# Graph attention aggregate: part of the row sums moves from TensorE to GpSimd, the rest is packed four to a set

**Profiler page.** One profiled execution on the slowest core, in us unless ns is written; L12 is line 12 of the kernel. 1 busy time (PEld: TensorE's weight loads), 2 busy tenths in 40 slices (PEclk: granted clock), 3 DMA queues, 4 the chain that ended last, 5 costly groups with the idle time before them and its releaser, 6 DMA issues. The chain is left out here.

```text
span 3668.7 us, 49039 instructions
## 1 busy us (share of the span) xinstructions
PE 3477.2 (95%) x19180; PEld 1308.0 (36%) x19180; DVE 2047.8 (56%) x2587; ACT 1557.0 (42%) x1705; POOL 192.6 (5%) x245
## 2 busy tenths in 40 slices
PE   5888999999999999999685999999999999999998
PEld 2443555555555555554232222222222222222222
DVE  5882223323233232232577777777777777777776
ACT  2331111111111111111234666666666666666665
POOL 1220000000000000000232000000000000000000
PEclk8999999999999999999897999999999999999999
DMA  2222221221222222220211333333333332333332
GB/s 80 73 67 92 64 64 63 66 66 63 68 64 63 66 66 63 65 67 17 63 49 55 87 92 84 89 92 92 93 94 92 96 94 81 92 92 92 92 94 63
DMA packets 117313, 276.35 MB, mean 75 GB/s; under 512 B 9856, under 2 KB 9856, under 8 KB 117184
## 3 DMA queue, kind: packets, MB, share of 16 engines
q1 hardware_dynamic: 104816, 232.29, 21.3%
q0 software_dynamic: 12368, 42.21, 3.5%
HBM read 249.30 MB, written 25.17 MB: 75 GB/s over the span
## 5 line engine op out<-in xcount | busy, mean ns | idle before, releaser
L958 DVE SCALAR_TENSOR_TENSOR w_w<-w_adj,w_w 128x2048 f32<-128x2048 f32 x512 | 1167.5, 2290 | 286.8 <-ACT w_w L929 281.5
L929 ACT ACTIVATE w_w<-w_psD,neg_unit 128x1024 f32<-128x1024 f32 x1024 | 1085.7, 1112 | 556.8 <-PE w_psD L1019 556.8
L1040 PE MATMUL w_psO<-w_w,feats 128*64 128x512 f32 x4096 | 993.1, 606 | 0.0
L589 PE MATMUL a_psS<-hT_hi,a_gT 128*128 128x512 f16 x2048 | 651.6, 380 | 11.1 <-DMA a_gT<-g_dram 11.1
L623 ACT ACTIVATE a_pT_hi<-a_psT 128x512 f16<-128x512 f32 x256 | 152.6, 597 | 1036.0 <-PE a_psT L580 1036.0
L1031 PE MATMUL w_psR<-w_w,w_ones 128*32 128x512 f32 x4096 | 546.4, 605 | 0.0
L1040 PEld LDWEIGHTS w_psO<-w_w,feats 128*64 128x64 f32 x4096 | 248.6, 136 | 723.3 <-issue 710.7
L656 DVE CUSTOM_DVE_ANT_0 a_scores<-a_psS,a_adj,a_row_scale 128x512 f32<-128x512 f32 x256 | 192.2, 751 | 353.5 <-PE a_psS L589 340.8
L589 PE MATMUL a_psS<-hT_lo,a_gT 128*128 128x512 f16 x1024 | 389.2, 380 | 0.0
L600 PE MATMUL a_psU<-v_hi,a_pT_lo 128*128 128x512 f16 x1024 | 388.1, 379 | 0.0
L600 PE MATMUL a_psU<-v_lo,a_pT_hi 128*128 128x512 f16 x1024 | 388.1, 379 | 0.0
(11 more groups left out here) (162 smaller groups left out, 1849.1 us busy)
## 6 DMA issues: line engine op xcount, KB each, us to landing
w_adj<-adjT SPq DMA_DIRECT2D x256, 512.0 KB, 3.7
a_adj<-adj SPq DMA_DIRECT2D x128, 512.0 KB, 3.7
q_xin<-x SPq DMA_DIRECT2D x32, 256.0 KB, 2.6
g_dram<-q_gT POOLq DMA_DIRECT2D x32, 256.0 KB, 2.3
a_gT<-g_dram SPq DMA_DIRECT2D x32, 256.0 KB, 3.9
a_x_in<-x POOLq DMA_DIRECT2D x32, 256.0 KB, 3.0
x_dram<-a_x_out POOLq DMA_DIRECT2D x32, 256.0 KB, 2.3
g_xin<-x_dram SPq DMA_DIRECT2D x32, 256.0 KB, 2.6
```

What stands on the lines that cost most here:

```text
L589: mm = pe.matmul(psS[c % 2][:, :], gT[:, b.parity, g, t * P:(t + 1) * P], res[hT][:, t, c * TPC:(c + 1) * TPC, :], start=(i == 0), stop=(i ...
L929: act.activation(w[:, slot, 2 * i:2 * i + 2, :], psD[i][:, :].rearrange("p (a m) -> p a m", a=2), ACT.Exp, scale=res["neg_unit"][:, :]).th ...
L958: dve.scalar_tensor_tensor(out=w[:, slot, :, :], in0=adj[:, pair % AS, g % 2, :].unsqueeze(1).broadcast_to([P, GH, MC]), scalar=0.0, in1=w ...
L1040: mm = pe.matmul(psO[pair][F * i:F * i + F, :], feats[:, k, F * head:F * head + F], w[:, slot, 2 * pair + i, :], start=(k == 0), stop=(k = ...
```

**Old kernel.**

| what | value |
|---|---|
| median of three runs | 3672.61 us |
| profiled execution, its own time | 3670.28 us |
| its span | 3668.7 us |
| PE (TensorE matmul) busy | 3477.2 us, 95% |
| DVE (VectorE) busy | 2047.8 us, 56% |
| ACT (ScalarE) busy | 1557.0 us, 42% |
| POOL (GpSimd) busy | 192.6 us, 5% |
| L958 DVE, mask of one block | x512, mean 2290 ns |
| L929 ACT, exponential of two heads | x1024, mean 1112 ns |
| L1031 PE, sums in psR | x4096, 546.4 us busy |
| L1040 PE, products in psO | x4096, 993.1 us busy |

**Reference program.**

```python
feats = x @ kernels[h]
diff = (feats @ attn_self[h])[:, None] - (feats @ attn_neigh[h])[None, :]
dense = jnp.exp(-(diff * diff)) * (adj > 0)
dense = dense / (dense.sum(axis=1, keepdims=True) + EPS)
outs.append(dense @ feats + biases[h])
```

**Patch.** GpSimd keeps a running total over the blocks for heads 2 and 3 of the group (in each fourth block only head 3, in the last two blocks none). TensorE sums the remaining units of block and head, and at the end of a part the two running totals, as units of a queue: whenever four are waiting they go to the four column tiles, whichever heads they are. So the stationary operand is no longer a column of ones but `pick`, which puts the sum of head `a` into row `a` of a tile, and the turn back uses a small matrix `back` that adds the four tiles. In a part 51 additions of one head and one block go to GpSimd, and 77 units (75 and the two totals) stay on TensorE. A slot of `w` is now freed by TensorE (up to two blocks later) and by GpSimd.

```diff
+    POOL_HEADS = (2, 3)
+    POOL_ENDS = BLOCKS - 2
+    LINGER = 2
-        ones = sb("ones", [P, 32])
+        pick = sb("pick", [P, GH, 32])
+        back = sb("back", [P, GH])
+        partial = sb("partial", [P, 2, len(POOL_HEADS), MC])
...
+        def by_pool(k):
+
+            if k >= POOL_ENDS:
+                return ()
+            return POOL_HEADS[1:] if k % 4 == 3 else POOL_HEADS
...
+        def on_tensor(k):
+
+            return [a for a in range(GH) if a not in by_pool(k)]
+
+        def sums_of_part():
+
+            waiting, turns = [], []
+            for k in range(BLOCKS):
+                waiting += [(k, a) for a in on_tensor(k)]
+                turns.append([])
+                while len(waiting) >= GH:
+                    turns[k].append(waiting[:GH])
+                    waiting = waiting[GH:]
+            waiting += [(BLOCKS, a) for a in POOL_HEADS]
+            while waiting:
+                turns[-1].append(waiting[:GH])
+                waiting = waiting[GH:]
...
         def _(pool):
...
+            def add(g):
+
+                q, k = divmod(g, BLOCKS)
+                total = partial[:, q % 2, :, :]
+                pool.wait_ge(masked, g + 1)
+                if k == 1:
+                    if q >= 2:
+                        pool.wait_ge(w_used, BLOCKS * (q - 1))
+                    pool.tensor_tensor(total, w[:, (g - 1) % WS, POOL_HEADS[0]:POOL_HEADS[0] + len(POOL_HEADS), :],
+                                       w[:, g % WS, POOL_HEADS[0]:POOL_HEADS[0] + len(POOL_HEADS), :], ALU.add
+                                       ).then_inc(pool_added, 1)
+                    return
+                first, count = by_pool(k)[0], len(by_pool(k))
+                total = total[:, first - POOL_HEADS[0]:first - POOL_HEADS[0] + count, :]
+                pool.wait_ge(pool_added, pool_adds(g) - 1)
+                pool.tensor_tensor(total, total, w[:, g % WS, first:first + count, :], ALU.add).then_inc(pool_added, 1)
...
                 if g >= WS:
-                    act.wait_ge(w_used, g - WS + 1)
+                    act.wait_ge(w_used, g - WS + 1 + LINGER)
+                    act.wait_ge(pool_added, pool_adds(g - WS))
...
             def gather(g):
...
-                for a in range(GH):
-                    mm = pe.matmul(psR[32 * a:32 * a + 32, :], ones[:, :], w[:, slot, a, :],
-                                   start=(k == 0), stop=(k == BLOCKS - 1))
...
+                for turn, four in enumerate(sums_at[k]):
+                    for c, (block_of, a) in enumerate(four):
+                        if block_of == BLOCKS:
+                            pe.wait_ge(pool_added, pool_adds(g))
+                            source = partial[:, q % 2, a - POOL_HEADS[0], :]
+                        else:
+                            source = w[:, (g - k + block_of) % WS, a, :]
+                        if four is FIRST_SUMS and c == 0 and q:
+                            pe.wait_ge(outT_copied, (PAIRS + 1) * q)
+                        mm = pe.matmul(psR[32 * c:32 * c + 32, :], pick[:, a, :], source, start=(four is FIRST_SUMS),
+                                       stop=(k == BLOCKS - 1 and turn == len(sums_at[k]) - 1), skip_group_check=True)
                 mm.then_inc(w_used, 1)
...
-                for i in range(PAIRS + 1):
-                    mm = pe.transpose(psN[:, i * P:(i + 1) * P], outT[:, i, t * P:(t + 1) * P], ident[:, :])
-                mm.then_inc(nat_ready, 1)
...
+                for i in range(PAIRS):
+                    pe.transpose(psN[:, i * P:(i + 1) * P], outT[:, i, t * P:(t + 1) * P], ident[:, :])
+                pe.matmul(psN[:, PAIRS * P:PAIRS * P + GH], outT[:, PAIRS, t * P:(t + 1) * P], back[:, :],
+                          start=True, stop=True).then_inc(nat_ready, 1)
```

More of the change, by code:

```diff
@@ L881, in aggregate @@
         dist_ready, exped, masked, w_used = sem("dist_ready"), sem("exped"), sem("masked"), sem("w_used")
-        summed, mixed, outT_copied = sem("summed"), sem("mixed"), sem("outT_copied")
+        mixed, outT_copied = sem("mixed"), sem("outT_copied")
+        pool_added, back_ready = sem("pool_added"), sem("back_ready")
         nat_ready, eps_added, recip_ready, divided = sem("nat_ready"), sem("eps_added"), sem("recip_ready"), sem("divided")
@@ L894, in at, with pool_adds @@
             return o // GROUPS, o % GROUPS, k
+        def by_pool(k):
+            if k >= POOL_ENDS:
+                return ()
+            return POOL_HEADS[1:] if k % 4 == 3 else POOL_HEADS
+        def pool_adds(g):
+            q, k = divmod(g, BLOCKS)
+            return (POOL_ENDS - 1) * q + min(max(k + 1, 2), POOL_ENDS) - 1
+        def on_tensor(k):
[12 more added lines that the diff above has]
+                waiting = waiting[GH:]
+            assert all(k - unit[0] <= LINGER for k in range(BLOCKS - 1) for four in turns[k] for unit in four)
+            return turns
+        sums_at = sums_of_part()
         @block.sync
@@ L906, in _ @@
         def _(pool):
-            pool.memset(ones[:, :], 1.0).then_inc(const_ready, 1)
+            pool.memset(pick[:, :, :], 0.0).then_inc(const_ready, 1)
+            pool.wait_ge(const_ready, 1)
+            pool.memset(pick[:, :, :].rearrange("p a r -> p (a r)")[:, 0::33], 1.0).then_inc(const_ready, 1)
             pool.dma_start(bias[:, :], res["biases"].partition_broadcast(P)).then_inc(bias_loaded, 16)
+            def add(g):
+                q, k = divmod(g, BLOCKS)
+                total = partial[:, q % 2, :, :]
[11 more added lines that the diff above has]
+                pool.tensor_tensor(total, total, w[:, g % WS, first:first + count, :], ALU.add).then_inc(pool_added, 1)
             for q in range(PARTS):
+                for k in range(1, ADD_AT + 3):
+                    if by_pool(k):
+                        add(q * BLOCKS + k)
                 if q:
@@ L915, in _ @@
                 pool.dma_start(x1[:, :, :], x1_view[chunk, group]).then_inc(x1_loaded, 16)
+                for k in range(ADD_AT + 3, BLOCKS):
+                    if by_pool(k):
+                        add(q * BLOCKS + k)
             pool.wait_ge(y_ready, PARTS)
@@ L932, in copy_out @@
             def copy_out(q):
-                act.wait_ge(summed, q + 1)
                 if q:
                     act.wait_ge(nat_ready, MT * q)
+                for i in range(PAIRS):
+                    act.wait_ge(mixed, PAIRS * q + i + 1)
+                    act.activation(outT[:, i, :], psO[i][:, :], ACT.Copy).then_inc(outT_copied, 1)
+                act.wait_ge(w_used, BLOCKS * (q + 1))
                 act.activation(outT[:, PAIRS, :], psR[:, :], ACT.Copy).then_inc(outT_copied, 1)
[L937 to L942, removed]
             for g in range(STEPS):
@@ L965, in divide @@
                 dve.wait_ge(nat_ready, MT * q + t + 1)
-                sums = psN[:, PAIRS * P:(PAIRS + 1) * P].rearrange("p (a r) -> p a r", a=GH)[:, :, 0]
+                sums = psN[:, PAIRS * P:PAIRS * P + GH]
                 dve.tensor_scalar(recip[:, t, :], sums, SUM_EPS, None, ALU.add).then_inc(eps_added, 1)
@@ L991, in add_x1 @@
                                          op0=ALU.max, op1=ALU.add).then_inc(y_ready, 1)
+            dve.tensor_reduce(back[:, :], ident[:, :].rearrange("p (c r) -> p r c", c=GH)[:, 0:GH, :], AX.X, ALU.add
+                              ).then_inc(back_ready, 1)
             for g in range(STEPS):
@@ L1027, in gather @@
                 pe.wait_ge(masked, g + 1)
-                if k == 0 and q:
-                    pe.wait_ge(outT_copied, (PAIRS + 1) * (q - 1) + 1)
-                for a in range(GH):
-                    mm = pe.matmul(psR[32 * a:32 * a + 32, :], ones[:, :], w[:, slot, a, :],
-                                   start=(k == 0), stop=(k == BLOCKS - 1))
-                if k == BLOCKS - 1:
-                    mm.then_inc(summed, 1)
                 for pair in range(PAIRS):
                     if k == 0 and q:
-                        pe.wait_ge(outT_copied, (PAIRS + 1) * (q - 1) + pair + 2)
+                        pe.wait_ge(outT_copied, (PAIRS + 1) * (q - 1) + pair + 1)
                     for i in range(2):
@@ L1041, in gather @@
                                        w[:, slot, 2 * pair + i, :], start=(k == 0), stop=(k == BLOCKS - 1))
-                    if k == BLOCKS - 1 and pair < PAIRS - 1:
+                    if k == BLOCKS - 1:
                         mm.then_inc(mixed, 1)
+                for turn, four in enumerate(sums_at[k]):
[9 more added lines that the diff above has]
+                                       stop=(k == BLOCKS - 1 and turn == len(sums_at[k]) - 1), skip_group_check=True)
                 mm.then_inc(w_used, 1)
@@ L1050, in turn_back @@
                     pe.wait_ge(divided, MT * q + t)
-                for i in range(PAIRS + 1):
-                    mm = pe.transpose(psN[:, i * P:(i + 1) * P], outT[:, i, t * P:(t + 1) * P], ident[:, :])
-                mm.then_inc(nat_ready, 1)
```

(8 more changed lines are left out.)

**Estimate beforehand.** TensorE bounded the kernel before; with the change, VectorE's 2.39 and GpSimd's 1.82 us exclude each other, 4.21 us per block. 512 blocks take 2155 instead of 1633 us, 522 more: about 4195 us, range 3500 to 4320.

**Effect.** Run time went up by 10.7%.

The kernel with the change takes 4064.1 us (median of four, 4063.55 to 4065.12) against 3672.49 us beside it: 1.1066 times as long, 95% interval 1.1047 to 1.1085, which is 391.6 us more. The profiled execution has a span of 4063.0 us.

A forecast was written before the change was run, and what follows sets the result against it.

The forecast's parts named there:

- the rival: Aggregate stage: 1.80 us is GpSimd's own pace, nothing excludes anything; 2.87 us per block hides beside TensorE, about 3505 us; faster 0.27.
- The main cause: Aggregate stage: VectorE's mask and GpSimd's additions, each reading two SBUF inputs, exclude each other; 522 us more.
- TensorE's relief: Sums on TensorE: 20 sets instead of 32 per part, 12 x 0.99 us x 16 parts, 190 us no longer needed.
- The sum of the two engines: Aggregate stage, per block: VectorE's 2.39 us and GpSimd's 1.82 us cannot overlap, so a block takes 4.21 us.

**Why the prediction was right in its sense and 130 us too high.**

The forecast was slower, 4195 us; 4064.1 us was measured, 391.6 us more than before where 522 were forecast. The range, 3500 to 4320 us, was drawn to hold the outcome of the rival too, so that the time lay inside it shows little. What the measurement supports is the direction, to which the forecast gave 0.70, and the mechanism.

**The main cause: right.** The prediction took one GpSimd product of 1.80 us, of which 0.66 us lay beside a VectorE product, for a wait of 0.66 and work of 1.14, and concluded that GpSimd's additions and VectorE's mask exclude each other because both read two SBUF tensors. That is what makes the kernel slower. It was read from a pair of instructions in another stage, in which VectorE went first and lost nothing; that VectorE's mask would be delayed in its turn was a guess, and it came true. In the kernel after, the mask grew from 2290 to 3797 ns; with the additions replaced by stores that read nothing (sums incomplete) it took 2289 ns and the kernel 3569.86 us; and with the mask's one input moved from SBUF to PSUM, all 51 additions per part kept, the kernel took 3647.47 us.

**The rival: wrong.** It held that 1.80 us is GpSimd's own pace for one head, that nothing is excluded, and that the kernel comes down to about 3505 us. Beside a mask with one SBUF input an addition of two heads took 2372 ns and one of one head 1278 ns. By the Trainium skill, page "GPSIMD Engine Reference", section "Elementwise — side-by-side cycle accounting", a two-input addition of 2048 elements takes 4497 ns. The times measured here agree: carried on by the same step (1094 ns for 512 elements more) they give an estimate of 4560 ns for 2048.

**TensorE's relief: too large, and without effect.** The prediction gave 0.99 us to each of 192 sets, 190 us. A set is the four matmuls that sum four units at once, 12 of them less in each of 16 parts. With the additions left out and the relief kept the kernel gained 110 us (3563.2 against 3673.22): in a block without sums TensorE waits 0.42 us for ScalarE to empty the distance tiles, so a block falls from 3.19 to 2.68 us only. In the change none of it counted: with all sums back on TensorE and the additions kept the kernel took 4054.73 us, no more than with the relief.

**The sum of the two engines: the term that was mis-sized.** The prediction added VectorE's 2.39 us and GpSimd's 1.82 us to 4.21 us for a block, against 3.19 before. Measured from the first mask to the last it is 4.015 against 3.248. So the block before was put 0.06 us too short (3.19 is a block without the turning back of a part, which TensorE does four times per part), which is some 29 us; and the sum was 0.2 us too long, some 100 us. Each engine's own time was put too low: VectorE's 299.52 of 400 us are 2.43 us in a block of 3.248, and GpSimd's additions take 1.91 us (22 of 2.37 and 7 of 1.27 us over 32 blocks). What made the sum too long are two overlaps that the prediction had put at nothing. Masks that alternate with additions of two heads start 4.37 us apart, where 2.29 + 2.37 would be 4.66: 0.29 us of each turn overlap, and with 29 additions in 32 blocks that is 0.26 us per block. And VectorE's 2.43 us hold the division's small steps, 0.15 + 0.18 + 0.42 us four times per part, 0.09 us per block. They run beside an addition: two turns with these steps in between took 8.73 us, as long as two without. 2.43 + 1.91 - 0.26 - 0.09 = 3.99, where 4.015 was measured; the last 0.03 us is not traced.

**The clock: no cause.** The mean granted clock of TensorE is 0.94 in the steady part after the change, where TensorE is busy 313.73 of 400 us. With all sums back on TensorE it was 0.99 and the time the same within 10 us.

**What to carry to other kernels.**

Before additions like these, with two SBUF inputs, go from a busy engine to an idle GpSimd, add GpSimd's time to that of VectorE's instructions with two SBUF inputs: in these runs the two share one budget, and only what fits into it beside the bound is free. VectorE's other large instructions count too, since they stand in the same queue. Here one head in 21 of 32 blocks fitted and won 1.1%, 29 did not and lost 0.5%, and the change with 51 head-wide additions lost 10.7%. Moving one of VectorE's inputs to PSUM makes room: with half of the mask read out of PSUM ahead of the exponential and 45 additions per part the kernel took 3599.88 us, 2.0% less than before.

**What the runs showed of the hardware.**

- Exclusion shows as busy time, not as idle time: a mask that alternates with additions reads as a busy 4.43 us (median), with no releaser, and only the comparison with 2.29 us gives it away.
- The change-over between the two engines overlaps by about 0.29 us in each pair of instructions: alternating masks start 4.37 us apart, against 2.29 + 2.37. The records of two masks in a row overlap by 0.08 us, so the time from start to start is the one to add up, not the 4.43 us of a record.
- A GpSimd memset of 1024 elements per partition (954 ns) beside the mask costs it nothing (2289 ns).
- An instruction that isn't excluded still pays when it stands behind one that is: the mask out of PSUM started late behind a mask of 2.41 us instead of 1.21.
- The exponential of 1024 elements per partition took 1110 ns out of PSUM, 1191 ns out of PSUM with its bias from a tile, and 1242 ns out of SBUF with its bias from a tile (the last two in one run): of the difference the bias is the larger part.
